# Building the residual constant of a graph pipeline in two pairs of graphs on GpSimd, with the masked node weights between the pairs

### Which function is being tuned?

```python
def gnn0(x, adj):                       # W, b
    return adj @ (x @ W + b) / adj.sum(-1, keepdims=True)
def gnn1(x, adj, mask):                 # Wqk, Wv
    q, k = split(x @ Wqk)
    agg = adj @ (k * mask[:, :, None])
    w = mask * sum(q * agg, -1) / sqrt(256)
    return softmax(w, axis=1)[:, :, None] * (x @ Wv)
def gnn2(x, adj):                       # attention, 8 heads
    scores = (q @ k.T) * 32 ** -0.5 * (adj + adj)
    return (softmax(scores) @ v) @ Wo + bo
def gnn3(x, adj):                       # two hypergraph convolutions
    h = layernorm(relu(conv(x, adj, W1, b1)), gamma, beta)
    return conv(h, adj, W2, b2) + x
def conv(x, adj, W, b):                 # H = (adj != 0)
    return Dn * (H @ (Be * (H.T @ (x @ W.T)))) + b
x = layernorm(x + gnn0(x, adj)); x = layernorm(x + gnn1(x, adj, mask))
x = layernorm(x + gnn2(x, adj)); x = layernorm(x + gnn3(x, adj))
```

### Which lines change?

`c3`, until now made for all four graphs by one multiplication and one addition of 128x1024 elements, is made in two steps, `c3.0` for graphs 0 and 1 and `c3.1` for graphs 2 and 3, each a multiplication and an addition of 128x512. In the loop `wm.0+` stands between the two; in the last group, which has no `wm`, they follow one another. The semaphore counts are changed to go with it: `x3b` of a graph waits for its own pair alone. The lists of the other engines and the PSUM banks stay as they were.

```diff
+PAIRS = G // 2
   (GpSimd's list in the loop)
-        probs.2 ln0_root.2+ ln2_root.1 ln0_root.3+ probs.3 c3.0 wm.0+ ln3_root.0 ln2_root.2 ln2_root.3
+        probs.2 ln0_root.2+ ln2_root.1 ln0_root.3+ probs.3 c3.0 wm.0+ c3.1 ln3_root.0 ln2_root.2 ln2_root.3
   (GpSimd's list for the last group)
-        probs.1 dmax.0 dinv.0 probs.2 ln2_root.0 probs.3 ln2_root.1 c3.0 ln2_root.2 ln2_root.3 x3b.0
+        probs.1 dmax.0 dinv.0 probs.2 ln2_root.0 probs.3 ln2_root.1 c3.0 c3.1 ln2_root.2 ln2_root.3 x3b.0
...
-                after(pool, c3_half, q)
+                after(pool, c3_half, q * PAIRS)
                 pool.tensor_tensor(d_cnt[:, :], d_half[:, :], mp[:, :, P + 1], ALU.mult).then_inc(dcnt_made, 1)
...
             def c3_(q, g):
+                two = slice(2 * g, 2 * g + 2)
                 pool.wait_ge(dcnt_made, q + 1)
-                after(pool, x3b_made, q * G)
-                pool.tensor_tensor(c3[:, :, :], bw_all[:, :].unsqueeze(1).to_broadcast([P, G, D]),
-                                   d_cnt[:, :].unsqueeze(2).to_broadcast([P, G, D]), ALU.mult).then_inc(c3_half, 1)
-                pool.wait_ge(c3_half, q + 1)
-                pool.tensor_tensor(c3[:, :, :], c3[:, :, :], b2_all[:, :].unsqueeze(1).to_broadcast([P, G, D]), ALU.add)\
+                after(pool, x3b_made, before(q, 2 * g + 1, G))
+                pool.tensor_tensor(c3[:, two, :], bw_all[:, :].unsqueeze(1).to_broadcast([P, 2, D]),
+                                   d_cnt[:, two].unsqueeze(2).to_broadcast([P, 2, D]), ALU.mult).then_inc(c3_half, 1)
+                pool.wait_ge(c3_half, q * PAIRS + (g + 1))
+                pool.tensor_tensor(c3[:, two, :], c3[:, two, :], b2_all[:, :].unsqueeze(1).to_broadcast([P, 2, D]), ALU.add)\
                     .then_inc(c3_made, 1)
...
             def x3b_(q, g):
                 pool.wait_ge(norm_made["ln2"], nth(q, g))
-                pool.wait_ge(c3_made, q + 1)
+                pool.wait_ge(c3_made, q * PAIRS + (g // 2 + 1))
```

### What did one profiled run look like?

One profiled execution on the slowest core, in us unless ns is written; L12 is line 12 of the kernel. 1 busy time (PEld: TensorE's weight loads), 2 busy tenths in 40 slices (PEclk: granted clock), 3 DMA queues, 4 the chain that ended last, 5 costly groups with the idle time before them and its releaser, 6 DMA issues. The chain is left out here.

```text
span 1753.1 us, 52062 instructions
## 1 busy us (share of the span) xinstructions
PE 1725.9 (98%) x15358; PEld 1557.1 (89%) x15358; DVE 1457.4 (83%) x4038; ACT 1445.5 (82%) x4463; POOL 1381.3 (79%) x2825
## 2 busy tenths in 40 slices
PE   8999999999999999999999999999999999999997
PEld 6889888999889898889998998988899989989886
DVE  7988888888888888888888888888888888888886
ACT  4888888888888888888888888888888888888886
POOL 4777778787788877787877888777878778887776
PEclk9999999999999999999999999999999999999999
DMA  4111101111001111011110011110111100111000
GB/s 132 31 44 43 33 16 34 42 42 37 19 27 42 42 42 33 16 34 42 42 37 20 27 42 42 42 33 16 34 42 42 36 21 27 42 42 42 27 6 22
DMA packets 93590, 62.94 MB, mean 36 GB/s; under 512 B 8430, under 2 KB 92924, under 8 KB 93564
## 3 DMA queue, kind: packets, MB, share of 16 engines
q1 hardware_dynamic: 92748, 61.58, 11.7%
q10 hardware_dynamic: 816, 1.05, 0.2%
HBM read 45.82 MB, written 16.78 MB: 36 GB/s over the span
## 5 line engine op out<-in xcount | busy, mean ns | idle before, releaser
L785 ACT ACTIVATE z<-z,z_max 128x128 f32<-128x128 f32 x1024 | 399.8, 398 | 5.0 <-DVE z_max L1125 3.7
L886 POOL TENSOR_TENSOR ln_rs<-ln_ve,minus_half 128x1 f32<-128x1 f32 x640 | 352.6, 551 | 50.1
L889 POOL TENSOR_SCALAR ln_nm<-ln_mv,ln_rs 128x1 f32<-128x1 f32 x640 | 170.6, 267 | 110.1 <-POOL ln_rs L886 110.0
L884 POOL TENSOR_TENSOR ln_ve<-ln_mv,eps_col 128x1 f32<-128x1 f32 x640 | 122.7, 192 | 163.1 <-DVE ln_mv L1031 162.8
L906 POOL TENSOR_TENSOR z<-z,z_rcp 128x1024 f32<-128x1024 f32 x128 | 243.1, 1899 | 8.7 <-DVE z_rcp L1132 5.5
L516 PE MATMUL ps<-w2T,mnT 128*128 128x256 f32 x1536 | 209.0, 284 | 0.0
L516 PE MATMUL ps<-w1T,txT 128*128 128x512 f32 x768 | 204.5, 403 | 0.2 <-DVE txT L1041 0.2
L785 ACT ACTIVATION_READ_ACCUMULATOR z<-z,z_max 128x1 f32 x1024 | 200.0, 195 | 0.0
L516 PEld LDWEIGHTS ps<-w2T,mnT 128*128 128x128 f32 x1536 | 188.1, 188 | 4.2 <-DVE mnT L1041 0.4
L1041 DVE TENSOR_TENSOR mnT<-ps,mnT 128x512 fp32r<-128x512 f32 x128 | 86.7, 678 | 111.5 <-ACT mnT L716 111.5
L1125 DVE TENSOR_REDUCE z_max<-z 128x4 f32<-128x512 f32 x256 | 170.2, 675 | 0.1
(11 more groups left out here) (154 smaller groups left out, 4912.4 us busy)
## 6 DMA issues: line engine op xcount, KB each, us to landing
x_in<-in_x_dram SPq DMA_DIRECT2D x128, 128.0 KB, 2.1
a_hold<-in_adj_dram SPq DMA_DIRECT2D x128, 128.0 KB, 2.2
out_dram<-y_out SPq DMA_DIRECT2D x128, 128.0 KB, 1.7
a_in<-in_adj_dram SPq DMA_DIRECT2D x128, 64.0 KB, 1.9
h<-in_L_gnn_W_dram SPq DMA_DIRECT2D x2, 512.0 KB, 7.1
x<-in_L_gnn_Wqk_dram ACTq DMA_DIRECT2D x1, 512.0 KB, 3.9
y_out<-in_L_gnn_W_dram ACTq DMA_DIRECT2D x1, 256.0 KB, 4.5
y_out<-in_L_gnn_Wv_dram ACTq DMA_DIRECT2D x1, 256.0 KB, 5.1
```

Of the source, the lines that this page charges most:

```text
L785: m = act.activation(z[:, g % 2, h, :], z[:, g % 2, h, :], ACT.Exp, bias=z_max[:, g % 2, h:h + 1], accum_out=z_sum[:, g % 2, h:h + 1])
L884: pool.tensor_tensor(ve[n][:, g:g + 1], mv[n][:, g, 1:2], (eps4_col if n == "ln4" else eps_col)[:, :], ALU.add).then_inc(eps_made[n], 1)
L886: pool.tensor_tensor(rs[n][:, g:g + 1], ve[n][:, g:g + 1], minus_half[:, :], ALU.pow).then_inc(root_made[n], 1)
L889: pool.tensor_scalar(nm[n][:, g:g + 1], mv[n][:, g, 0:1], rs[n][:, g:g + 1], -1.0, ALU.mult, ALU.mult).then_inc(shift_made[n], 1)
```

### What were the times without the change?

| | before |
|---|---|
| median of 3 runs | 1755.57 us (1755.36 to 1756.53) |
| profiled execution, its own time | 1754.82 us |
| span in its profile | 1753.1 us |
| PE busy | 1725.9 us (98%) |
| PE weight loads busy | 1557.1 us (89%) |
| DVE busy | 1457.4 us (83%) |
| ACT busy | 1445.5 us (82%) |
| POOL busy | 1381.3 us (79%) |

### What did the forecast say?

TensorE was taken to set the time: each of 29 passes trades a 0.27 us wait for 0.47 us, about 0.2 us longer, or 6 us, plus some tenths in the last group, giving 1761.5 us, range 1751 to 1768.

### What happened to the run time?

Slower: a run takes 0.77% more time than it did.

The changed kernel takes 1769.11 us (median of 4 runs, 1768.90 to 1769.70), the kernel before 1755.46 us in the same session: a ratio of 1.0077, 95% interval 1.0065 to 1.0090, or 13.65 us slower. Slower was forecast, but by 6 us (1761.5 us, range 1751 to 1768), and the time lies just above the range.

The account below looks back on a forecast made before the run.

Parts of the forecast that it names:

- the wait for the masked weights: TensorE's idle time once a pass, 0.27 us, 7.7 us over 29 passes; claimed to go away with only half of c3 ahead.
- a new wait at the inner norm's products: TensorE, at the products needing ScalarE's normalization in the fourth layer: claimed to wait about 0.47 us a pass.
- the size of GpSimd's delay: GpSimd, root of the fourth layer's inner norm: claimed to start at about 933.77 and not 932.63 us, 1.14 us later.
- the half constant: Half of c3 on GpSimd: taken as 2.27 us, half of 4.33 plus about 0.1, an estimate for starting more operations.
- The few tenths put down for the last group: Last group, after the passes: claimed to add some tenths of a us to the 6 us loss.
- The other outcome that was named: Cheaper halves or more slack at the norm: new wait vanishes, removed 7.7 us stand, 1748 us; faster by over 0.2%: chance 0.16.

### Why the prediction had the sign right and the size wrong

**The main cause.** The forecast was 1761.5 us, 6 us slower; measured were 1769.11 us. The kernel became 13.65 us slower because GpSimd, whose work before had run without a gap there, reached the masked node weights before their input was there, stood idle for 0.86 us in each pass, and then did the second half of the residual constant (2.36 us to the next operation) ahead of the root of the fourth layer's inner norm. That root, ScalarE's normalization behind it and TensorE's products behind that came so late that TensorE waited. Counted from the end of VectorE's last node weight (the input of the masked weights), the root started 2.65 us behind it where it had started 1.32 us behind it. Of these 1.33 us, 0.86 are the idle time and 0.39 what the split adds to the work (two halves in a row took 4.72 us, the whole 4.33). With the root moved into the idle time, and the same operations, the kernel took 1743.18 us, 25.9 us less than the change and 12.3 us less than before; with the split but the masked weights at their old place, behind both halves, it took 1769.72 us. A pass (the median of the 31, from one transpose of the masked weights on TensorE to the next) is 53.59 us before, 54.03 us with the change and 53.19 us with the root moved. The 0.44 us between the first two, 31 times, are 13.6 us.

**That the wait for the masked weights would go: right, and mis-sized.** The profile before showed 0.27 us of idle time of TensorE in each pass, 7.7 us in all, and the forecast gave that back. What TensorE really gained there was 0.42 us: its transpose of the masked weights started 1.42 us behind the last node weight before (931.31 to 932.73 us) and 1.00 us behind it after (939.37 to 940.37 us); the medians of the 31 passes are 1.43 and 1.00. The other 0.15 us had stood in the records as busy time, as two pairs of rows show, the first two before and the last two after:

```profile
931.76 0.71 PE L610 MATMUL ps<-mp,x 128*128 128x128 f32 x4
...
932.73 0.27 PE L540 MATMUL ps<-ident,wm 128*4 128x128 f32 x1 [0.25 <-POOL wm L925]
```

```profile
939.82 0.71 PE L611 MATMUL ps<-mp,x 128*128 128x128 f32 x4
...
940.37 0.27 PE L541 MATMUL ps<-ident,wm 128*4 128x128 f32 x1
```

With the wait, the products ahead of the transpose had ended (932.47 us) before it started; without it, it starts at 940.37 us while their records run on to 940.53 us. The Trainium skill, "TensorE: Matmul & The Clock Gate", section "Step-by-step: what each phase is for", says that the drain of one matmul overlaps the filling for the next. The trace fits that: the records overlap by 0.16 us where nothing waits and not at all where something does. The ends of matmuls are modelled in the profile, so whether the drain alone makes up the 0.16 us is not shown.

**That a new wait at the inner norm's products would take its place: right, and mis-sized.** It was put at 0.47 us. With the root moved ahead, so that TensorE waits at neither place, the products' first weight load starts 2.94 us behind the transpose of the masked weights (926.23 to 929.17 us); with the change 3.81 us behind it (940.37 to 944.18). That is 0.87 us, and both are also the medians of the 31 passes. Of the miss of 0.40 us, 0.15 are the same hidden overlap seen from the other side: TensorE comes to the products 0.42 us earlier, not 0.27. They cancel against the larger gain above.

**The step that failed is the size of the new wait, and in it the size of GpSimd's delay.** The rest of the miss, about 0.25 us in each pass, is not cancelled: each pass was said to trade 0.27 us for 0.47, a loss of 0.20, and traded 0.42 for 0.87, a loss of 0.45. The root was said to start 1.14 us later and started 1.33 us later. Half of these 0.19 us is the restart: the masked weights start 0.13 us behind the last weight where the forecast let them start 0.04 us behind it. The other half is the half constant, which takes 2.36 us up to the next operation (939.66 to 942.02) where 2.27 were put. Of the rest, 0.05 us pass between the end of the normalization and the weight load, where the forecast put nothing. Three terms of under a tenth each doubled a net that was itself the small difference of two larger terms. The passes were also counted as 29, as often as the old wait is listed; the new one comes in all 31 passes of the loop. The few tenths put down for the last group did come: a weight load of TensorE there (line 611), in front of which no wait was listed before, waits 0.52 us for a normalization.

**Why halves cost more than half.** A whole multiplication took 1.896 us and a half 1.042; a whole addition 2.391 and a half 1.291. The whole ones, before:

```profile
L962 POOL TENSOR_TENSOR c<-c,b_all 128x1024 f32<-128x1024 f32 x32 | 76.5, 2391 | 2.5
L959 POOL TENSOR_TENSOR c<-bw_all,d_cnt 128x1024 f32<-128x1024 f32 x32 | 60.7, 1896 | 0.0
```

If the rest grows with the size, 0.19 us of each operation doesn't shrink (2 × 1.042 − 1.896, and 2 × 1.291 − 2.391); the masked weights, an operation with only 4 elements in each partition, took 0.203 us, nearly all of it this cost. So a half constant, one multiplication and one addition, takes 0.19 us more than half of the whole; the forecast put 0.1 us for that, from no row. With the split but the old order the two halves took 4.72 us, where the whole took 4.33. The Trainium skill, "GPSIMD Engine Reference", section "3.1 Elementwise — side-by-side cycle accounting", names a dispatch cost for every instruction on this engine, of a broadcast and a lookup in software; the trace agrees that each operation has a fixed cost, about 0.19 us, and does not show what it is made of.

**What carried the sign.** That GpSimd would wait for the last weight, and that its whole remaining half would then delay the root, was read rightly from three rows: the end of the weight, the start of the root and the weight load of the products. The other outcome that was named, a slack of the norm that swallows the delay and leaves 1748 us, did not come: the products wait for the normalization in each of the 31 passes. A second limit stood right behind it: with the second half one step further back, behind the first root, the kernel still took 1766.66 us, since TensorE then waited for the normalization that needs the fourth root in the same queue.

### What carries over to other kernels?

When a step is moved ahead in an in-order queue, look when its input comes: if the engine gets there sooner, the queue stands still, and every step behind pays for the idle time and for the work that was left to do ahead of it. Here it paid to put the step that was ready, 1.2 us of root work, into that gap, and the same operations went from 1769 to 1743 us. Where a forecast is the difference of a wait removed and a wait added, write down each handover from engine to engine (0.13 us from VectorE to GpSimd and 0.05 from ScalarE to TensorE here) and the fixed cost of each added operation, for their sum can be as large as the difference.

### What did the runs show of the hardware?

- On GpSimd an elementwise operation with two inputs of 512 elements in each partition took 54 to 55% of the time of one with 1024: 1.042 and 1.896 us, 1.291 and 2.391 us.
- A stop of TensorE costs more than the listed idle time: 0.27 us listed were worth 0.42 us, and 0.59 us listed in the pass shown (18.7 us in 32 waits) cost 0.87 us. The rest is booked as busy: records of matmuls that overlap by 0.16 us without the stop no longer do, and the mean of the products behind it is longer (281 ns, and 278 ns without it).
- GpSimd started 0.13 us after the end of the VectorE operation that it had waited for (939.37 and 939.50 us).
